# A Mamba stage in quads of 512 tokens with a channel-major scan

### What does this kernel compute?

```python
x = x + _layernorm(x)                   # as the kernel has it: X <- X + xn, and xn feeds the projection
zxbcdt = xn @ in_proj_w.T               # 512 z + 512 x + 128 B + 128 C + 8 dt columns
z, xBC, dt = jnp.split(zxbcdt, ...)
dt = softplus(dt + dt_bias)
xBC = silu(causal_conv4(xBC) + conv_b)  # four taps per channel
A = -exp(A_log); dA = exp(dt * A)
def step(h, inp):
    h = h * dA_t[:, :, None, None] + einsum('bh,bhp,bn->bhpn', dt_t, x_t, B_t)
    y = einsum('bhpn,bn->bhp', h, C_t)
y = ys + D[None, None, :, None] * xs
y = y * silu(z)
y = y * rsqrt(mean(y * y, -1) + EPS) * norm_w
out = y @ out_proj_w.T
```

### What was edited?

A unit of the projection, the convolution and the decays becomes a quad of 512 tokens; the scan keeps units of 128. All ten projected tiles (six for x, B, C and four for z) are channel-major, 128 channels by 512 tokens, in three PSUM buffers in turn. The padded copy goes: VectorE reads the taps from PSUM and adds them in place. The decays keep only the 32 by 32 diagonal blocks, so one part of 128 by 1024 serves four units, and the sum along time is one unrounded product per half. VectorE multiplies by C·B (256 elements for each partition) and writes the four diagonal blocks of the scan matrix with the skip term D added; the rest of that matrix is zeroed once. The scan gives channel-major columns, so the turn of the gated rows goes; VectorE gates instead of GpSimd. The sum of squares goes over GpSimd (two additions) and a matmul with a column of ones. The loops are written out, in seven steps p of four slots j. The core of the new text:

```diff
+QUADS = 4
+ABC = 6
+TILES = ABC + ZT
...
+        psP = [pb(f"psP{i}", [P, QT]) for i in range(3)]
+        psX = pb("psX", [P, DI])
+        psY = pb("psY", [P, ZT, P])
+        psO = pb("psO", [P, 512])
+        psG = pb("psG", [P, 512])
         psT = pb("psT", [P, 512])
+        CB = psG[:, 0:L]
+        DT = psG[:, 256:256 + QUADS * NH]
+        SSQ = psO[:, 256:257]
...
+        def taps_done(q, m):
+            return 18 * q + 6 * (m // 2) + 4 + m % 2 + 1
...
+            def steps(q):
+                if quad(q):
+                    pool.wait_ge(s["dt"], q + 1)
+                    pool.tensor_tensor(dtri[:, :, :, :], tri[:, :].unsqueeze(1).unsqueeze(1).to_broadcast([P, QUADS, NH, L]),
+                                       dt[:, :, :].unsqueeze(3).to_broadcast([P, QUADS, NH, L]), ALU.mult).then_inc(s["dtri"], 1)
+                    pool.wait_ge(s["dtri"], q + 1)
+                    if q == 0:
+                        pool.wait_ge(s["a_set"], 1)
+                    else:
+                        pool.wait_ge(s["logs"], 2 * q)
+                    pool.tensor_tensor(ta[:, :, :, :], dtri[:, :, :, :],
+                                       A[:, :].unsqueeze(1).unsqueeze(3).to_broadcast([P, QUADS, NH, L]), ALU.mult).then_inc(s["ta"], 1)
...
+            def mixes(q):
+                if quad(q):
+                    pool.wait_ge(s["dec"], 2 * (q + 1))
+                    if q >= 2:
+                        pool.wait_ge(s["m1"], 4 * (q - 1))
+                    pool.tensor_tensor(mix[q % 2][:, :, :, :], dec[:, :, :, :], dtri[:, :, :, :], ALU.mult).then_inc(s["mix"], 1)
...
+            def square_sums(g):
+                if unit_ok(g):
+                    pool.wait_ge(s["y2"], g + 1)
+                    if g >= 1:
+                        pool.wait_ge(s["y2b"], g)
+                    pool.tensor_tensor(y2a[:, :, :], y2[g % 2][:, 0:2, :], y2[g % 2][:, 2:4, :], ALU.add).then_inc(s["y2a"], 1)
+                    pool.wait_ge(s["y2a"], g + 1)
+                    if g >= 2:
+                        pool.wait_ge(s["out"], g - 1)
+                    pool.tensor_tensor(y2b[g % 2][:, :], y2a[:, 0, :], y2a[:, 1, :], ALU.add).then_inc(s["y2b"], 1)
+            def out_power(g):
+                if unit_ok(g):
+                    pool.wait_ge(s["f_var"], g + 1)
+                    if g >= 2:
+                        pool.wait_ge(s["f_out"], g - 1)
+                    pool.tensor_tensor(fr[:, g % 2:g % 2 + 1], fe[:, g % 2:g % 2 + 1], half[:, 0:1], ALU.pow).then_inc(s["f_rstd"], 1)
...
+            def conv(q, pair, k):
...
+                        a = xa[q % 2][:, m, :].rearrange("p (b t) -> p b t", t=L)[:, :, d:L]
+                        src = psP[(TILES * q + m) % 3][:, :].rearrange("p (b t) -> p b t", t=L)[:, :, 0:L - d]
+                        dve.scalar_tensor_tensor(a, src, tapw(m, k), a, ALU.mult, ALU.add).then_inc(s["tap"], 1)
...
+            def scan_mix(g):
+                if unit_ok(g):
+                    q = g // 4
+                    dve.wait_ge(s["cb"], g + 1)
+                    dve.wait_ge(s["mix"], q + 1)
+                    dve.tensor_tensor(m1[g % 2][:, :, :], mix[q % 2][:, g % 4, :, :],
+                                      CB.unsqueeze(1).to_broadcast([P, NH, L]), ALU.mult).then_inc(s["m1"], 1)
+                    dve.wait_ge(s["m1"], g + 1)
+                    if g == 0:
+                        dve.wait_ge(s["consts"], 4)
+                        dve.wait_ge(s["skip_set"], 1)
+                    if g >= 2:
+                        dve.wait_ge(s["y"], g - 1)
+                    for b in range(BPG):
+                        r = slice(L * b, L * b + L)
+                        i = dve.tensor_tensor(blk[g % 2][r, :, r], m1[g % 2][r, :, :], skip[r, :, :], ALU.add)
+                    i.then_inc(s["blk"], 1)
+            def gate(g):
+                if unit_ok(g):
+                    dve.wait_ge(s["y"], g + 1)
+                    dve.wait_ge(s["zact"], 4 * (g // 4) + 4)
+                    if g >= 2:
+                        dve.wait_ge(s["out"], g - 1)
+                        dve.wait_ge(s["y2"], g - 1)
+                    dve.tensor_tensor(yz[g % 2][:, :, :], psY[:, :, :], zs[(g // 4) % 2][:, :, P * (g % 4):P * (g % 4) + P],
+                                      ALU.mult).then_inc(s["yz"], 1)
+            def out_var(g):
+                if unit_ok(g):
+                    dve.wait_ge(s["out"], g + 1)
+                    if g >= 2:
+                        dve.wait_ge(s["f_rstd"], g - 1)
+                    dve.tensor_scalar(fe[:, g % 2:g % 2 + 1], SSQ, 1.0 / DI, EPS, ALU.mult, ALU.add).then_inc(s["f_var"], 1)
+            def finish(g):
+                if unit_ok(g):
+                    dve.wait_ge(s["f_rstd"], g + 1)
+                    dve.wait_ge(s["added"], g // 4 + 1)
+                    dve.scalar_tensor_tensor(X[:, g, :], psO[:, 0:D], fr[:, g % 2:g % 2 + 1], X[:, g, :],
+                                             ALU.mult, ALU.add).then_inc(s["f_out"], 1)
...
+            def slot(p, j):
+                g = 4 * p + j
+                finish(g - 3)
+                if j == 0:
+                    softplus_a(p + 1)
+                scan_mix(g)
+                if j < 2:
+                    for i in range(2):
+                        norm_stats(4 * (p + 2) + 2 * j + i)
+                if j < 3:
+                    conv(p + 1, j, 2)
+                if j == 0:
+                    softplus_b(p + 1)
+                if j < 2:
+                    for i in range(2):
+                        norm_aggr(4 * (p + 2) + 2 * j + i)
+                if j < 3:
+                    conv(p + 1, j, 1)
+                gate(g - 1)
+                if j == 0:
+                    softplus_c(p + 1)
+                if j == 1:
+                    norm_var(p + 2)
+                if j < 3:
+                    conv(p + 1, j, 0)
+                if j == 2:
+                    norm_apply(p + 2)
+                if j == 3:
+                    low(p + 2, 0)
+                    low(p + 2, 1)
+                out_var(g - 2)
+                if p == -2 and j == 2:
...
+            def first_tap(q, m):
+                if quad(q):
+                    act.wait_ge(s["proj"], TILES * q + m + 1)
+                    if q >= 2 and m == 0:
+                        act.wait_ge(s["xturn"], 4 * (q - 1))
+                        act.wait_ge(s["cb"], 4 * (q - 1))
+                    act.activation(xa[q % 2][:, m, :], psP[(TILES * q + m) % 3][:, :], ACT.Identity,
+                                   bias=cbias(m), scale=tapw(m, 3)).then_inc(s["acc"], 1)
...
+            def conv_act(q, pair):
+                if quad(q):
+                    act.wait_ge(s["tap"], taps_done(q, 2 * pair + 1))
+                    x = xa[q % 2][:, 2 * pair:2 * pair + 2, :]
+                    act.activation(x, x, ACT.Silu).then_inc(s["xact"], 1)
...
+            def squares(g):
+                if unit_ok(g):
+                    act.wait_ge(s["yz"], g + 1)
+                    if g >= 2:
+                        act.wait_ge(s["y2a"], g - 1)
+                    act.activation(y2[g % 2][:, :, :], yz[g % 2][:, :, :], ACT.Square).then_inc(s["y2"], 1)
...
+            def project(q, i):
+                if quad(q):
+                    n = TILES * q + i
+                    if q == 0 and i == 0:
+                        pe.wait_ge(s["abc_lo"], 1)
+                    if q == 0 and i == ABC:
+                        pe.wait_ge(s["z_lo"], 1)
+                    if i == 0:
+                        pe.wait_ge(s["xt_lo"], 2 * (q + 1))
+                    if n >= 3:
+                        q0, i0 = divmod(n - 3, TILES)
+                        if i0 < ABC:
+                            pe.wait_ge(s["tap"], taps_done(q0, i0))
+                        else:
+                            pe.wait_ge(s["zact"], ZT * q0 + i0 - ABC + 1)
+                    c = slice(col_of(i), col_of(i) + P)
                     for k in range(2):
+                        t = mm3(pe, psP[n % 3][:, :], (wh[:, k, c], wl[:, k, c]), (xh[q % 2][:, k, :], xl[q % 2][:, k, :]),
                                 k == 0, k == 1)
...
+            def state(g):
+                if unit_ok(g):
+                    q, r = g // 4, slice(P * (g % 4), P * (g % 4) + P)
+                    if g % 4 == 0:
+                        pe.wait_ge(s["xact"], 3 * (q + 1))
+                        if q + 1 < QUADS:
+                            pe.wait_ge(s["sp_v"], q + 2)
+                    if g:
+                        pe.wait_ge(s["m1"], g)
+                    for b in range(BPG):
+                        c = slice(r.start + L * b, r.start + L * b + L)
+                        t = pe.matmul(psG[L * b:L * b + L, 0:L], xa[q % 2][:, 4, c], xa[q % 2][:, 5, c], start=True, stop=True)
+                    t.then_inc(s["cb"], 1)
+                    if g:
+                        pe.wait_ge(s["xt_out"], g)
+                    for m in range(ZT):
```

(283 more changed lines are left out.)

400 lines of the change are left out of this document (99 added, 301 removed).

### What did one profiled run look like?

The page is one execution under the profiler, slowest core; times in us unless marked ns, Lnnn a source line. Parts: engine busy times, 40 slices in busy tenths (PEclk is TensorE's granted clock), DMA queues, the critical chain, the costliest instruction groups (busy, mean ns, idle before and its releaser), DMA issues. The chain is left out here.

```text
span 1825.4 us, 31894 instructions
## 1 busy us (share of the span) xinstructions
PE 1478.5 (81%) x9766; PEld 1311.0 (72%) x9767; DVE 1347.0 (74%) x3329; ACT 852.6 (47%) x2279; POOL 732.4 (40%) x598
## 2 busy tenths in 40 slices
PE   2869999999999999868988886898950579966780
PEld 1657888888888888768878866788840579966780
DVE  5469999999999999568888855878761465576643
ACT  1336666666666656435656643333310246533340
POOL 2034444444444444214343335444417740054306
PEclk9989999999999999957777776767755679987895
DMA  9411010101011010020000000000004431121114
GB/s 326 125 38 34 26 32 26 32 27 32 26 29 29 26 32 27 4 80 1 1 0 0 0 1 1 1 1 0 1 0 184 147 103 34 46 92 46 35 35 138
DMA packets 51956, 82.97 MB, mean 45 GB/s; under 512 B 7040, under 2 KB 36800, under 8 KB 49856
## 3 DMA queue, kind: packets, MB, share of 16 engines
q1 hardware_dynamic: 31888, 41.34, 7.4%
q0 software_dynamic: 5376, 25.17, 4.0%
q10 hardware_dynamic: 14640, 15.82, 2.5%
HBM read 54.72 MB, written 27.59 MB: 45 GB/s over the span
## 5 line engine op out<-in xcount | busy, mean ns | idle before, releaser
L370 POOL TENSOR_TENSOR a_K<-a_r 128x512 f32<-128x512 f32 x128 | 174.8, 1366 | 239.6 <-DVE a_r L446 239.6
L1917 DVE CAST e_dh<-e_mid 128x256 fp32r<-128x256 f32 x168 | 82.3, 490 | 111.3 <-ACT e_mid L1872 111.3
L27 PE MATMUL a_psK<-a_xh,wkh 128*128 128x256 f32 x512 | 159.0, 311 | 1.4 <-DVE a_xl L427 1.4
L27 PE MATMUL e_ps<-e_xh,e_w1h 128*128 128x256 f32 x336 | 102.0, 303 | 64.9 <-ACT e_mid L1872 60.7
L29 PE MATMUL a_psK<-a_xh,wkl 128*128 128x256 f32 x512 | 145.9, 285 | 0.0
L28 PE MATMUL a_psK<-a_xl,wkh 128*128 128x256 f32 x512 | 145.6, 284 | 0.0
L633 PE MATMUL a_psS<-a_K,a_Q 128*128 128x289 f32 x512 | 138.2, 411 | 1.9 <-POOL a_K L370 1.9
L1872 ACT ACTIVATE e_mid<-e_ps,e_be 128x256 f32<-128x256 f32 x168 | 78.1, 475 | 108.4 <-DVE e_dl L1919 99.2
L922 DVE SCALAR_TENSOR_TENSOR m_acc<-m_pad,m_cols,m_acc 128x128 f32<-128x128 f32 x288 | 111.3, 457 | 19.0 <-ACT m_pad L1077 19.0
L412 DVE SCALAR_TENSOR_TENSOR a_cen<-a_C,a_mv,gb 128x256 f32<-128x256 f32 x128 | 119.3, 973 | 0.0
L27 PEld LDWEIGHTS e_ps<-e_xh,e_w1h 128*128 128x128 f32 x336 | 67.3, 200 | 70.9 <-ACT e_mid L1872 64.2
(11 more groups left out here) (311 smaller groups left out, 4951.5 us busy)
## 6 DMA issues: line engine op xcount, KB each, us to landing
a_C<-in_ctx SPq DMA_DIRECT2D x64, 256.0 KB, 2.6
e_w<-in_e_w POOLq DMA_DIRECT2D x16, 1024.0 KB, 5.3
token_rows<-zero ACTq DMA_DIRECT2D x1, 6400.0 KB, 25.0
expert_rows<-zero ACTq DMA_DIRECT2D x1, 6400.0 KB, 44.9
expert_rows<-e_yr SPq DMA_DIRECT2D x23, 256.0 KB, 2.2
e_xs<-token_rows SPq DMA_DIRECT2D x22, 256.0 KB
a_xt<-tail_values SPq DMA_DIRECT2D x64, 33.0 KB
X<-in_x SPq DMA_DIRECT2D x4, 512.0 KB, 7.7
```

What stands on the lines that cost most here:

```text
L27: eng.matmul(out, a[0], b[0], start=start, stop=False)
L370: pool.tensor_tensor(K[j % 2][:, 2 * G:2 * G + 2, 0:256], r1[G][:, :, :], r2[G][:, :, :], ALU.add).then_inc(s["keys"], 1)
L1917: dve.tensor_copy(dh[:, f, :], mid[f % 2][:, :]).then_inc(s["hi"], 1)
```

### What were the times without the change?

| what | value |
|---|---|
| time, median of 3 (lowest, highest) | 1823.28 us (1821.42, 1829.98) |
| span of the profiled execution (it lies within the timed range) | 1825.4 us |
| busy: TensorE, VectorE, ScalarE, GpSimd | 81%, 74%, 47%, 40% of the span |
| mean granted TensorE clock | 0.846 |
| Mamba stage: first instruction of any engine, start of the last | 774.31 us, 1095.75 us |
| first projection matmul of the stage | 791.59 us |

### What happened to the run time?

Faster: a run takes 3.9% less time than it did.

The kernel after takes 1753.34 us, the median of four runs (1752.78 to 1757.2), against 1822.35 us before: a ratio of 0.9605, 95% interval 0.9571 to 0.9640. The span of its profiled execution is 1755.4 us, the one before had 1825.4.

A forecast was written before the change was run, and what follows sets the result against it. TensorE and VectorE, both nearly full, were taken to bound the stage. Three full quads (165 us), weights (16), first quad's projections (35) and last scans with drain (43) made 259 us instead of 322, giving 1760 us, between 1715 and 1800.

The forecast's parts named there:

- TensorE and VectorE both nearly full, and both to drop: In the Mamba stage, TensorE busy 178 and VectorE 169 of 200 us before; both were to have less work per unit.
- TensorE at 12 to 13 us for a unit: TensorE's busy time for a unit of 128 tokens in the stage, put at 12 to 13 us instead of about 15.5.
- The sum: The prediction's addition of the stage's parts: 259 us instead of 322, a gain of 63.
- the saving of 3.8 us: TensorE's projections for a unit at the slow clock: 10.2 us with narrow matmuls, 6.4 with fifteen wide ones.
- VectorE at 8 or 9 us for a unit: VectorE's busy time for a unit, block writes included, to drop from about 15 us to 8 or 9.
- The saving of the taps: VectorE's convolution taps: 18 of 447 ns, 8.0 us for a unit; 18 wide ones of 683 ns, 3.1 us.
- 55 us for a full quad: Four slots of a quad in the stage at 12, 17, 13 and 13 us, 55 in all; three full quads 165 us.
- the two waits named: Projections wait for taps to free one of three PSUM buffers; VectorE's finish waits for output, variance and GpSimd's 550 ns power.
- The ends: Stage start and end: 16 us for weights, 35 for the first quad's projections alone, 43 for last scans and drain.
- The total: The stage at 259 us instead of 322, a gain of 63 us; the kernel at 1760 us.
- The way to the other side: TensorE idles between bursts, stays at slow clock, steps run one after another: 75 us a quad, about 1850 us; slower: 0.06.

### Why was the prediction right on the time and off in its terms?

**The main cause.** The gain comes first from wider projections and the higher clock that came with them, then from wider taps. A product that moves 512 columns past one set of 128 by 128 weights replaces four that each load weights for 128 columns. A narrow product starts every 0.11 us at 2.4 GHz and every 0.213 us at 1.2, a wide one every 0.235 and 0.427 us, so four narrow ones cost about twice the wide one at either level. With the six x, B and C tiles put back to 128 columns, and nothing else, the kernel took 1806.5 us, where the kernel before takes 1829.0 on the same chip; the kernel after is at 0.9605 of the kernel before, this one at 0.9885. So 51 of the 72 us gained are lost again, and TensorE is busy 91% of the stretch with projections, about as before. With the taps alone put back to 128 tokens 21 us were lost (1778.9 us), with both put back 63 (1817.7 us). The other 9 us belong to the rest of the rewrite, net of a start that became 9 us longer, and are not split further.

**TensorE and VectorE both nearly full, and both to drop: right.** TensorE fell from 89% to 75% of its stretch, VectorE from 85% to 60%. The two kernels with one width put back rank them, 51 to 21 us. But neither bounds the stage alone: of 73.5 us more of busy TensorE in the one and 27 us more of VectorE's taps in the other about 70% and 80% showed, since a projection waits for the taps of an earlier one and a tap for its projection.

**TensorE at 12 to 13 us for a unit: too high.** In the three full quads it is busy 109.9 us for twelve units, 9.2 us each. The sum priced the projections at 1.2 GHz before and after, from rows of one slow burst. But of the distances between neighbouring narrow products in the trace of the kernel before, 299 of 545 are those of 2.4 GHz, and so are 139 of 210 between wide ones in the kernel after. The mean distances are 0.160 us narrow and 0.384 us wide before, and 0.306 us wide after. An estimate from these is 8.1 us of projections for a unit before and 4.6 after, where the sum had 10.2 and 6.4. Both were too high by about two, so the saving of 3.8 us came out near, at 3.5, and that is luck.

With the projections put back to 128 columns the granted clock of the projection stretch is 0.71, where the kernel after has 0.87, and 432 of 563 narrow distances are those of 1.2 GHz; there the clock stayed at 1.2 GHz through bursts without a gap, such as 852.62 to 860.30 us. By the mean distances, 0.190 us for the 576 narrow products and 0.306 for the 144 wide ones that they replace, TensorE has an estimated 65 us more to do; with both at 2.4 GHz it would be 576 × 0.111 less 144 × 0.235, 30 us. So more than half of TensorE's extra time came with the lower clock. No run has the width without the clock, so the share of each in the 51 us is not shown.

A narrow product at 2.4 GHz starts every 0.11 us, although 128 columns would be past in 53 ns (512 columns starting 0.43 us apart at 1.2 GHz are one column each cycle). Products that move only 8 columns start just as far apart at either level. Two of 128 columns from the kernel before, and two of 8 from the kernel after, each with weights of 128 by 128:

```profile
932.40 0.28 PE L28 MATMUL m_psA<-m_xl,m_wh 128*128 128x128 f32 x1
932.51 0.28 PE L29 MATMUL m_psA<-m_xh,m_wl 128*128 128x128 f32 x1
```

```profile
880.84 0.25 PE L27 MATMUL m_psG<-m_wh,m_xh 128*128 128x8 f32 x1
880.95 0.25 PE L28 MATMUL m_psG<-m_wl,m_xh 128*128 128x8 f32 x1
```

So up to 128 columns it is not the columns that are paid for; what the two kinds share is a load of 128 by 128 weights for each product. The Trainium skill, TensorE: Matmul & The Clock Gate, section LDWEIGHTS (loading the stationary operand), puts a weight load of P columns at about P / 1.2 ns, which by estimate is 107 ns for 128. The 0.11 us at 2.4 GHz agree with it; at 1.2 GHz the measured distance is 0.213 us, twice that.

**VectorE at 8 or 9 us for a unit: a little high.** It is busy 88.95 us for twelve, 7.4 each. The saving of the taps was put at 8.0 less 3.1 us for a unit; by busy sums it is 6.8 less 3.0, since neighbouring taps overlap, and 102 of them with a mean of 447 ns fill 38.3 us, not 45.6. Nor is 447 ns what a narrow tap takes. Of the 288 in the kernel before, 256 ran with no GpSimd instruction beside them and took 343 ns, and 32 ran beside one and took 1,371 ns in the mean. So only part of VectorE's saving is width: the 288 taps filled 111.3 us in the kernel before, and 74.9 us when the kernel after did them in 128 tokens but read from PSUM, none over 347 ns; the 72 wide ones fill 47.9. The first step of 36 us is about what the 30 longest narrow taps cost beyond the others (43.2 us for 30, where 30 others fill some 8). The sum took the whole step for width. What the end of these collisions is worth in time is not shown; it is part of the rest of the rewrite.

**55 us for a full quad: too high by six on the mean.** By the starts of the quads' first C·B products the three took 46.3, 54.9 and 46.2 us, 147.5 in all where the sum had 165. Of the two waits named, the one for PSUM buffers is there: TensorE stands 29.4 us of the 147.5 waiting for taps. The one for GpSimd's power is there too, 13.6 us of VectorE's time, but its price stays open. Cut from 4.47 to 0.96 us by moving GpSimd's decay products behind the power, it left the time at 1752.0 us, 0.9581 (0.9553 to 0.9609) against 0.9605 (0.9571 to 0.9640). What TensorE waits for there is VectorE's run of block writes, taps and gate, and the moved products made the block writes 2.5 us longer, which took back most of the 3.5 us.

**The ends: mis-sized, both ways.** Weights were put at 16 us and took 26.1 to the first projection, as GpSimd made low weights ahead of the norm's power, VectorE did set-up work ahead of the first low part, and a whole quad must be turned before the first product. The first quad alone took 32.2 us for 35, the last scans and the drain 31.9 for 43.

**The total: near, in part by luck.** The stage was put at 259 us and took 238; the gain was put at 63 us and measured 69. With 238 in the sum, 322 less 238, or 84 us, would have come off and the time would have been put at 1739 us, against 1753.3 measured. Ten of these 14 us are the attention stage, which the change does not touch: 250.2 us in the execution that the sum was taken from and 260.2 in that of the kernel after. A second execution of the kernel before has 258.0 us there and 313.5 us for the Mamba stage, where the first had 320.6.

**The way to the other side** asked for a TensorE left at 1.2 GHz between its bursts. It does idle up to 8.2 us between them, but the clock was 0.87 in the full quads.

### What carries over to other kernels?

Where TensorE is full of products with 128 moving columns, count the distance of starts at 128 and at 512 columns and at both clocks before anything else, and count how often each clock occurs: the wide form gains in the distance, and here it ran at the higher clock more of the time as well (0.87 against 0.71). A wait that the trace shows on an engine need not set the time: take it away once, and see what runs beside the instruction that moves into its place. Before a loss in an untouched stage is explained, read that stage in a second execution of the same kernel. Cost short instructions by their busy sum, not by count times duration, and compare the median with the mean: a mean far above it hides a few long ones with a cause of their own.

### What did the runs show of the hardware?

A VectorE addition of 32 by 256 with both inputs in SBUF takes 416 ns (median), but up to 2,044 ns where GpSimd multiplies 128 by 1024 beside it. Of the 64 in the kernel after, 62 had no GpSimd instruction beside them and were short, and the two beside such a product took 681 and 2,044 ns; each ended 0.28 us after the GpSimd product. With the decay products moved, six were long, all of them beside such a product, and the four block writes of one slot took 4.20 us instead of 1.71. The narrow taps show the same: with both inputs in SBUF, in the kernel before, 30 of the 32 that met a GpSimd instruction took 811 to 1,987 ns; with one input in PSUM 84 met one and none was longer than the rest. Minimum, median and longest of the additions in the kernel after, of the taps in the kernel before, and of narrow taps that read PSUM:

```profile
L1004 DVE TENSOR_TENSOR m_blk<-m_m,m_skip x64: 412/416/2044, 836.2 to 1003.3; 32x256 f32<-32x256 f32 x64
```

```profile
L922 DVE SCALAR_TENSOR_TENSOR m_acc<-m_pad,m_cols,m_acc x288: 335/343/1987, 799.2 to 1075.8; 128x128 f32<-128x128 f32 x144
```

```profile
L989 DVE SCALAR_TENSOR_TENSOR m_xa<-m_psP,m_cols,m_xa x288: 307/332/347, 807.7 to 994.2; 128x124 f32<-128x124 f32 x48, 128x120 f32<-128x120 f32 x48, 128x116 f32<-128x116 f32 x48
```

The Trainium skill, SBUF — State Buffer, section Who interferes with whom, says that a VectorE instruction with two SBUF inputs contends with a GpSimd instruction that reads SBUF, and that the port pair they share is an exclusive lock. The measured lengths agree with that.
